# Cross-attention levels turned by crossbar DMA transposes instead of TensorE transposes, with a third score buffer

## The chip, the cores and the metric

One core of a Trainium2 chip. Its engines run side by side, each through its own queue of instructions in order, and wait for each other on semaphores: TensorE (PE, with its weight loads PEld), VectorE (DVE), ScalarE (ACT), GpSimd (POOL) and SyncE (SP), which issues the DMAs. The metric is the device time of one execution in microseconds (us).

## The reference, cut to what matters

A decoder layer over x of shape 4 x 256 x 256: causal self-attention, cross-attention on a context of 4 x 256 rows, and a gated FFN with ternary weights. The change lies in the cross-attention, in which all 1024 rows of x attend to all 1024 rows of the context, in 16 heads of 16 columns:

```python
q = (x @ Wq + bq).reshape(1, B * N, H, hd)
kv = (cond @ Wkv + bkv).reshape(1, -1, 2, H, hd)
...
q = _fq_sym(q, axis=-1)
k = _fq_sym(k, axis=-1)
v = _fq_sym(v, axis=2)
attn = jnp.einsum('bhqd,bhkd->bhqk', q, k)
attn = jax.nn.softmax(attn.astype(jnp.float32), axis=-1)
attn = _fq_unsigned(attn, axis=-1)
out = jnp.einsum('bhqk,bhkd->bhqd', attn, v)
```

`_fq_unsigned` rounds each row of the softmax to 256 levels between 0 and its maximum. So the kernel needs no softmax as such: exp(score - maximum) x 255, rounded to an integer, is the level, and the row's sum divides the result at the end.

## The kernel before

The 1024 rows of x are T = 8 tiles of 128. The cross-attention runs over NX = 128 heads in order: head number n is head h of tile t, with t, h = divmod(n, 16). For one head:

- x_scores (PE) multiplies the head's query rows (96 x 128, the key split into three parts) with all 1024 keys, into one of two score buffers of two PSUM banks each, `ps_x[n % 2]`. It waits until the exp of head n - 2 has read the buffer.
- x_max (DVE) takes the row maximum, x_bias (POOL) makes a bias of it, and x_exp (ACT) writes the levels, 128 rows x 1024 keys as 16-bit integers, and their sum.
- x_turn (PE) transposes the levels in eight blocks of 128 x 128 into PSUM (`ps_y`, banks 0 and 1), and a copy turns the integers into bf16 in `levelsT`: levT_copy on DVE for five heads in eight, levT_copy_act on ACT for three (`ON_ACT`).
- x_pv (PE) multiplies the turned levels with the value levels, eight products into bank 2, XLAG = 4 heads behind the scores.

Each engine's order is written out by hand: the four loops over n in the program (on POOL, ACT, DVE and PE) say at which h of a tile its other work stands. That work is of two kinds. For the tile before: z_recip and z_out (DVE: result over row sums), z_scale (POOL), zT and zT_copy (turned by PE through bank 3, copied by ACT), y2 and add_y2 (projection and residual), and for every pair of tiles the third norm, ln3_stats, ln3_pow, x3_norm, x3, x3_hi and x3_low. For the tile after: the second norm, its transposes xT2, the product q, its quantisation, and the transposes qs0 and qs1, which ACT copies into `q_rows` (q_rows_copy, two halves). PE's items of these kinds (`MISC`) share bank 3: each waits until the one before has been read (misc_free). DVE, ACT and POOL have nothing to do in this stage beyond this. The self-attention ahead of it uses a ring of banks 0, 1 and 3 for its products; the FFN follows it.

SP has issued its last load (context, wkv, bkv) long before the cross-attention starts, and then waits for the outputs of the FFN.

Of the kernel before, what the change touches and what calls it, by code (L numbers as in the profile page):

```python
# [32 lines left out]
F32 = mybir.dt.float32  # L33
# [10 lines left out]
def build(nc, ctx, x, ctx_2048, Wq, Wk, Wv, Wo, gq, gk, xWq, xbq, xWkv, xbkv, xWp, xbp, w1, w3, w2, out):  # L44
# [143 lines left out]

    levels = sb("levels", [P, 3, T * P], U16)
    levelsT = sb("levelsT", [P, 4, T * P], BF16)  # L190
    z = sb("z", [P, D], F32)
# [16 lines left out]

    big = [pb(f"big{i}", [P, 2, 512], F32) for i in range(2)]
    bank = [pb(f"bank{i}", [P, 512], F32) for i in range(4)]  # L210
    ps_s = [big[0][:, 0, :], big[0][:, 1, :], big[1][:, 0, :]]
# [75 lines left out]
    levels_ready = sem("levels_ready")  # L287
    levels_turned = sem("levels_turned")
    copied_by_dve = sem("copied_by_dve")
    copied_by_act = sem("copied_by_act")  # L290
    xpv_done = sem("xpv_done")
# [114 lines left out]
    NX = T * XH  # L406
    ON_ACT = (0, 3, 6)

    def copied_wait(eng, n):

        a = sum(1 for m in range(n + 1) if m % 8 in ON_ACT)
        if n % 8 in ON_ACT:
            eng.wait_ge(copied_by_act, a)
        else:
            eng.wait_ge(copied_by_dve, n + 1 - a)
    ps_x = [big[0], big[1]]
    ps_y = [bank[0], bank[1]]
    ps_z = bank[2]
    ps_m = bank[3]
    XLAG = 4  # L420

    MISC = {1: "xT2", 3: "q", 6: "zT", 8: "y2", 11: "qs0", 14: "qs1"}

    def misc_at(t, h):

        if h == 15 and t in (2, 4, 6):
            return ("x3", t // 2 - 1)
        if h not in MISC:
            return None  # L430
        k = MISC[h]
        tt = t - 1 if k in ("zT", "y2") else t + 1
        return (k, tt) if 0 <= tt < T else None
# [42 lines left out]
    def _(sp):  # L476
# [25 lines left out]
        sp.dma_start(ctx_sb[:, :, :], ctx_2048.rearrange("b (q p) d -> p (b q) d", p=P)).then_inc(lx["ctx"], 16)  # L502
        sp.dma_start(bkv_sb[:, :], xbkv.rearrange("(a n) -> a n", a=1).to_broadcast([P, 2 * D])).then_inc(lx["bkv"], 16)
        for t in range(T):
            sp.wait_ge(out_ready, t + 1)
            sp.dma_start(outr[:, t, :], x_sb[:, t, :]).then_inc(out_stored, 16)
# [3 lines left out]
    def _(pool):  # L510
# [144 lines left out]
        for n in range(NX):  # L655
            t, h = divmod(n, XH)
            x_bias(n)
            if h == 13 and t + 2 < T:
                ln2_pow(t + 2)
            if h == 3 and t:  # L660
                z_scale(t - 1)
            if h == 7:
                add_bp(t)
            if h == 13 and t in (2, 4, 6):
                ln3_pow(t // 2 - 1)

# [14 lines left out]
    def _(act):  # L681
# [184 lines left out]
        def x_exp(n):  # L866

            t, h = divmod(n, XH)
            act.wait_ge(xbias_ready, n + 1)
            if n >= 3:  # L870
                act.wait_ge(levels_turned, n - 2)
            if h == 0 and t >= 2:
                act.wait_ge(z_ready, t - 1)
            act.activation(levels[:, n % 3, :], ps_x[n % 2][:, :, :].rearrange("p a b -> p (a b)"), ACT.Exp,  # L874
                           bias=xbias[:, n % 4, :], scale=xq_scale[:, t % 2, h:h + 1],
                           accum_out=xsum[:, t % 2, h:h + 1]).then_inc(levels_ready, 1)

        def levT_copy_act(n):

            act.wait_ge(levels_turned, n + 1)  # L880
            if n >= 4:
                act.wait_ge(xpv_done, n - 3)
            act.activation(levelsT[:, n % 4, :], ps_y[n % 2][:, :].bitcast(U16), ACT.Copy).then_inc(copied_by_act, 1)  # L883

# [5 lines left out]

        for n in range(NX + 2):
            t, h = divmod(n, XH)
            if n >= 2 and (n - 2) % 8 in ON_ACT:
                levT_copy_act(n - 2)
            if n < NX:
                x_exp(n)
            if n < NX:
                if h == 1 and t + 1 < T:
                    x2T_copy(t + 1)
                if h == 6 and t:  # L900
                    zT_copy(t - 1)
                if h in (11, 14) and t + 1 < T:
                    q_rows_copy(t + 1, (h - 11) // 3)
                if h == 15 and t in (2, 4, 6):
                    x3_hi(t // 2 - 1)

# [27 lines left out]
    def _(dve):  # L934
# [277 lines left out]
        def x_max(n):  # L1212

            dve.wait_ge(xscores_ready, n + 1)
            if n >= 4:
                dve.wait_ge(xbias_ready, n - 3)
            dve.tensor_reduce(xmax[:, n % 4, :], ps_x[n % 2][:, :, :].rearrange("p a b -> p (a b)"), AX.X, ALU.max,  # L1217
                              negate=True).then_inc(xmax_ready, 1)
# [95 lines left out]

        def levT_copy(n):

            dve.wait_ge(levels_turned, n + 1)
            if n >= 4:
                dve.wait_ge(xpv_done, n - 3)
            dve.tensor_copy(levelsT[:, n % 4, :], ps_y[n % 2][:, :].bitcast(U16)).then_inc(copied_by_dve, 1)  # L1320

        def z_recip(t):
# [47 lines left out]
        PREP = {0: (ln2_c,), 5: (q_bias, q_amax), 6: (q_scales,), 8: (q_div,), 10: (q_round,)}  # L1370
        for n in range(NX + 2):
            t, h = divmod(n, XH)
            if n < NX:
                if n >= 2:
                    x_max(n)
                if h == 3 and t:
                    z_out(t - 1)
            if n >= 2 and (n - 2) % 8 not in ON_ACT:
                levT_copy(n - 2)
            if n < NX:  # L1380
                if h in PREP and t + 1 < T:
                    for step in PREP[h]:
                        step(t + 1)
                if h == 2 and t:
                    z_recip(t - 1)
                if h == 10 and t:
                    add_y2(t - 1)
                if h == 13 and t + 2 < T:
                    ln2_a(t + 2)
                    ln2_b(t + 2)  # L1390
                if t in (2, 4, 6):
                    if h == 12:
                        ln3_stats(t // 2 - 1)
                    if h == 14:
                        x3_norm(t // 2 - 1)
                if h == 0 and t in (3, 5, 7):
                    x3_low((t - 3) // 2)

# [34 lines left out]
    def _(pe):  # L1434
# [221 lines left out]
        def x_scores(n):  # L1656

            t, h = divmod(n, XH)
            if n >= 2:
                pe.wait_ge(levels_ready, n - 1)  # L1660
            if h == 0:
                pe.wait_ge(q_rows_ready, 2 * (t + 1))
            if n == 0:

                pe.wait_ge(k_rows_ready, T)
                pe.wait_ge(exp_done, NU)
                pe.wait_ge(pT_ready, NU)
            for c in range(2):
                ins = pe.matmul(ps_x[n % 2][:, c, :], q_rows[:, t % 2, h, :], k_rows[:, h // 2, c * 512:(c + 1) * 512], start=True, stop=True)  # L1669
            ins.then_inc(xscores_ready, 1)  # L1670
# [35 lines left out]

        def x_turn(n):

            if n == 0:

                pe.wait_ge(x1_ready, T)
            pe.wait_ge(levels_ready, n + 1)
            if n >= 2:
                copied_wait(pe, n - 2)
            dst = ps_y[n % 2][:, :].bitcast(BF16)
            for k in range(T):
                ins = pe.transpose(dst[:, k * P:(k + 1) * P], levels[:, n % 3, k * P:(k + 1) * P].bitcast(BF16), identB[:, :])  # L1717
            ins.then_inc(levels_turned, 1)

        def x_pv(n):  # L1720

            t, h = divmod(n, XH)
            copied_wait(pe, n)
            if n == 0:
# [3 lines left out]
            for k in range(T):  # L1728
                ins = pe.matmul(ps_z[:, h * XD:(h + 1) * XD], levelsT[:, n % 4, k * P:(k + 1) * P], v_levels[:, k, h * XD:(h + 1) * XD],  # L1729
                                start=(k == 0), stop=(k == T - 1))  # L1730
            ins.then_inc(xpv_done, 1)

        for n in range(NX + XLAG):
# [3 lines left out]
            if n >= XLAG:  # L1737
                x_pv(n - XLAG)
            if 2 <= n < NX + 2:
                x_turn(n - 2)  # L1740
            if n < NX and misc_at(t, h):
# [3 lines left out]
        def hidden(m):  # L1745
# [4 lines left out]
            if m == 0:  # L1750

                pe.wait_ge(levels_ready, NX)
                copied_wait(pe, NX - 2)
                copied_wait(pe, NX - 1)
            if m >= 3:
# [54 lines left out]
```

## Time and profile before

| | us |
|---|---|
| median of three runs | 606.22 |
| lowest and highest | 604.71, 612.0 |
| profiled execution, span | 607.5 |
| PE, DVE, ACT, POOL busy | 490.4, 470.2, 452.0, 195.7 |

The span runs from the first to the last instruction of the profiled execution. The page gives no time around it; the execution's own time is taken as its span, 1.3 us over the median of the three runs. Busy times are sums over the whole span; what a change in the cross-attention is worth is read in its own stretch, some 300 to 563 us.

### The profile page before, as it was taken

What the parts mean: (1) busy time and instruction counts of PE and PEld (TensorE: products, weight loads), DVE (VectorE), ACT (ScalarE), POOL (GpSimd) and SP (SyncE); (2) the same over time, 40 slices, a digit from 0 to 9 for tenths busy, and PEclk for the clock granted to TensorE, in tenths of its full rate; (3) what the DMA queues carried; (4) which work ended last, traced back from release to release, by engine and by line L of the source; (5) the groups of instructions that cost most, each with busy time, mean ns of one, the idle gap of its engine ahead of it and who ended that gap; (6) DMA issues with size and microseconds to landing.
All of it is one profiled execution on the core that took longest, in us unless ns stands there. A gap on an engine that the chain in (4) does not pass through costs nothing.

```text
span 607.5 us, 14324 instructions
## 1 busy us (share of the span) xinstructions
PE 490.4 (81%) x5046; PEld 366.7 (60%) x5046; DVE 470.2 (77%) x888; ACT 452.0 (74%) x1164; POOL 195.7 (32%) x359
## 2 busy tenths in 40 slices
PE   3788998989889989876877877787776777886887
PEld 1566885889679957665555555555545555555445
DVE  5678858685768576877688999989898989987654
ACT  5598977587859756766179898888888888888432
POOL 2345545155415444453111221212221212121333
PEclk9999999999999989999689899979998989878799
DMA  8640000000000300000000000000000000000001
GB/s 276 192 140 2 2 2 1 2 3 1 2 1 2 122 2 2 2 2 0 1 1 3 2 1 1 2 2 2 1 2 1 1 3 2 2 1 2 1 19 52
DMA packets 10246, 12.97 MB, mean 21 GB/s; under 512 B 748, under 2 KB 8000, under 8 KB 10176
## 3 DMA queue, kind: packets, MB, share of 16 engines
q1 hardware_dynamic: 10176, 12.06, 6.1%
q8 instruction: 41, 0.67, 0.5%
q14 instruction: 29, 0.24, 0.1%
HBM read 11.01 MB, written 1.05 MB: 20 GB/s over the span
## 4 chain that ended last, share of the span: by engine, by line
PE 34%; issue 31%; DVE 14%; ACT 10%; POOL 9%; DMA 1%; POOLq 0%; DVEq 0%; SPq 0%; ACTq 0%
PE bank L1443 7%; PE bank L1513 6%; POOL xbias L633 4%; PE bank L1556 4%; ACT levels L874 3%; PE big L1761 2%; PE big L1528 2%; PE big L1543 2%; PE big L1669 2%; DVE xmax L1217 2%; PE bank L1620 2%; DVE pT_lo L1028 2%; PE bank L1500 1%; PE bank L1777 1%; PE bank L1717 1%
## 5 line engine op out<-in xcount | busy, mean ns | idle before, releaser
L874 ACT ACTIVATE levels<-big,xbias,xq_scale 128x1024 uint16<-128x1024 f32 x128 | 154.1, 1204 | 40.3 <-POOL xbias L633 38.8
L1217 DVE TENSOR_REDUCE xmax<-big 128x1 f32<-128x1024 f32 x128 | 156.2, 1222 | 25.2 <-PE big L1669 24.0
L1669 PE MATMUL big<-q_parts,q_rows 96*128 96x512 bf16 x256 | 84.2, 414 | 57.1 <-ACT levels L874 51.4
L633 POOL TENSOR_SCALAR xbias<-xmax,xq_scale 128x1 f32<-128x1 f32 x128 | 37.0, 289 | 207.0 <-DVE xmax L1217 201.8
L1717 PE MATMUL bank<-identB,levels 128*128 128x128 bf16 x1024 | 84.8, 230 | 0.7 <-ACT levels L874 0.7
L562 POOL TENSOR_TENSOR probs<-probs,rsum 128x256 f32<-128x256 f32 (+1 forms) x64 | 53.0, 828 | 96.4 <-DVE rsum L1019 96.3
L1729 PEld LDWEIGHTS bank<-xnT_hi,levelsT 128*128 128x128 bf16 x1024 | 46.0, 99 | 34.2 <-issue 7.1
L759 ACT ACTIVATE probs<-big,ebias,rq 128x128 f32<-128x128 f32 (+1 forms) x128 | 64.7, 519 | 2.3 <-DVE ebias L1011 2.1
L1669 PEld LDWEIGHTS big<-q_parts,q_rows 96*128 96x128 bf16 x256 | 16.8, 102 | 80.5 <-ACT levels L874 73.2
L1717 PEld LDWEIGHTS bank<-identB,levels 128*128 128x128 bf16 x1024 | 64.0, 103 | 1.5 <-ACT levels L874 0.8
L1320 DVE CAST levelsT<-bank 128x1024 bf16<-128x1024 uint16 x80 | 54.5, 681 | 2.2 <-PE bank L1717 2.2
L883 ACT ACTIVATE levelsT<-bank 128x1024 bf16<-128x1024 uint16 x48 | 48.8, 1016 | 4.6 <-PE bank L1717 4.6
L779 ACT ACTIVATE oT_hi<-bank 128x256 f16<-128x256 f32 x64 | 25.2, 393 | 29.2 <-PE bank L1556 29.2
L1729 PE MATMUL bank<-xnT_hi,levelsT 128*128 128x16 bf16 x1024 | 45.7, 171 | 0.5 <-DVE levelsT L1320 0.5
L1556 PE MATMUL bank<-pT_hi,v_hi 128*128 128x256 f16 x96 | 27.1, 282 | 23.3 <-DVE pT_lo L1028 23.0
L1528 PE MATMUL big<-kT_hi,q_parts 128*128 128x128 f16 (+1 forms) x256 | 45.7, 246 | 0.0
L1028 DVE SCALAR_TENSOR_TENSOR pT_lo<-big,pT_hi 128x256 f16<-128x256 f32 (+1 forms) x64 | 35.3, 552 | 3.4 <-ACT pT_hi L771 3.0
L1443 PE MATMUL bank<-xnT_hi,w_hi 128*128 128x256 f16 x128 | 34.9, 273 | 3.1 <-DVE v_lo L1060 2.3
L1001 DVE TENSOR_REDUCE negmax<-big 128x2 f32<-128x256 f32 (+1 forms) x64 | 35.2, 550 | 1.6 <-PE big L1530 1.3
L716 ACT ACTIVATE bank<-bank 128x128 f32<-128x128 f32 x128 | 35.8, 294 | 0.1
L1513 PE MATMUL bank<-wo_hi,oT_hi 128*128 128x256 f16 x128 | 35.8, 280 | 0.0
L1513 PE MATMUL bank<-wo_lo,oT_hi 128*128 128x256 f16 x128 | 35.7, 279 | 0.0
(195 smaller groups left out, 1280.6 us busy)
## 6 DMA issues: line engine op xcount, KB each, us to landing
stage<-in_L_attn_Wq SPq DMA_DIRECT2D x4, 512.0 KB, 7.8
q_parts<-in_L_attn_Wo SPq DMA_DIRECT2D x1, 2048.0 KB, 15.7
stage<-in_L_ffn_w SPq DMA_DIRECT2D x2, 640.0 KB
ctx_sb<-in_ctx SPq DMA_DIRECT2D x1, 1024.0 KB, 6.1
out<-x_sb SPq DMA_DIRECT2D x8, 128.0 KB, 1.7
x_sb<-in_x SPq DMA_DIRECT2D x1, 768.0 KB, 10.6
stage<-in_L_ffn_w SPq DMA_DIRECT2D x1, 682.0 KB, 6.8
stage<-in_L_attn_Wk SPq DMA_DIRECT2D x1, 512.0 KB, 4.0
```

Of the source, the lines that this page charges most:

```text
L562: pool.tensor_tensor(p, p, rsum[:, s % 4, :].unsqueeze(2).to_broadcast([P, 2, K]), ALU.mult).then_inc(probs_ready, 1)
L633: pool.tensor_scalar(xbias[:, n % 4, :], xmax[:, n % 4, :], xq_scale[:, t % 2, h:h + 1], LN255, ALU.mult, ALU.add).then_inc(xbias_ready, 1)
L759: ins = act.activation(probs[:, s % 4, i, 0:K], ps_s[s % 3][:, i * K:(i + 1) * K], ACT.Exp, bias=ebias[:, s % 4, i:i + 1], scale=rq[:, b % ...
L874: act.activation(levels[:, n % 3, :], ps_x[n % 2][:, :, :].rearrange("p a b -> p (a b)"), ACT.Exp, bias=xbias[:, n % 4, :], scale=xq_scale ...
L1217: dve.tensor_reduce(xmax[:, n % 4, :], ps_x[n % 2][:, :, :].rearrange("p a b -> p (a b)"), AX.X, ALU.max, negate=True).then_inc(xmax_ready, 1)
L1320: dve.tensor_copy(levelsT[:, n % 4, :], ps_y[n % 2][:, :].bitcast(U16)).then_inc(copied_by_dve, 1)
L1443: ins = pe.matmul(out_ap, a[:, k, lhs_cols], c[:, k, rhs_cols], start=(n == 0), stop=(n == 3 * KT - 1))
L1513: ins = pe.matmul(ring_of(it)[:, 0:D], o[:, h, qt * P:(qt + 1) * P], w[:, h, :], start=(h == 0 and o is oT_hi and w is wo_hi), stop=(h == ...
L1528: pe.matmul(o, q_parts[:, b % 2, c, h, qt * P:(qt + 1) * P], k[:, b % 2, h // REP, 0:K], start=(c == 0 and k is kT_hi), stop=(c == 1))
L1669: ins = pe.matmul(ps_x[n % 2][:, c, :], q_rows[:, t % 2, h, :], k_rows[:, h // 2, c * 512:(c + 1) * 512], start=True, stop=True)
L1717: ins = pe.transpose(dst[:, k * P:(k + 1) * P], levels[:, n % 3, k * P:(k + 1) * P].bitcast(BF16), identB[:, :])
L1729: ins = pe.matmul(ps_z[:, h * XD:(h + 1) * XD], levelsT[:, n % 4, k * P:(k + 1) * P], v_levels[:, k, h * XD:(h + 1) * XD], start=(k == 0), ...
```

## The change

The levels are turned by DMA. Behind the context's loads SP's queue gets 128 `dma_start_transpose`, one per head: each waits for the head's levels, and for the values product of eight heads before to have read the slot, and writes the eight 128 x 128 blocks turned into `levelsT`, still as 16-bit integers. PE reads these bit patterns as fp16 weights: the integer i is the fp16 number i x 2^-24, and z_out multiplies by LEVEL = 2^24. The transposes on PE, their two PSUM banks and the copies on DVE and ACT go. The two banks become a third score buffer, so that scores wait for the exp of three heads before. There are four level buffers in place of three and eight turned ones in place of four, both in the memory of `stage`, where weights lay before. x_exp waits for the turn of head n - 4, x_pv for the turn of its own head, now XLAG = 6 heads behind the scores. z_out, zT, y2, qs0 and the third norm's items move to other places of the tile.

```diff
-    levels = sb("levels", [P, 3, T * P], U16)
-    levelsT = sb("levelsT", [P, 4, T * P], BF16)
+    LV, LT = 4, 8
+    levels = stage[:, 0:LV * T * P // 2].bitcast(U16).rearrange("p (l k) -> p l k", l=LV)
+    levelsT = stage[:, LV * T * P // 2:(LV + LT) * T * P // 2].bitcast(U16).rearrange("p (l k q) -> p l k q", l=LT, k=T)
...
-    big = [pb(f"big{i}", [P, 2, 512], F32) for i in range(2)]
-    bank = [pb(f"bank{i}", [P, 512], F32) for i in range(4)]
+    big = [pb(f"big{i}", [P, 2, 512], F32) for i in range(3)]
+    bank = [big[2][:, 0, :], big[2][:, 1, :]] + [pb(f"bank{i}", [P, 512], F32) for i in (2, 3)]
...
-    ps_x = [big[0], big[1]]
-    ps_y = [bank[0], bank[1]]
+    def turned_wait(eng, n):
+
+        eng.wait_ge(levels_turned[n % LT], 16 * (n // LT + 1))
+    NXB = 3
+    ps_x = big
...
-    XLAG = 4
+    XLAG = 6
+    LEVEL = 2.0 ** 24
-    MISC = {1: "xT2", 3: "q", 6: "zT", 8: "y2", 11: "qs0", 14: "qs1"}
+    MISC = {1: "xT2", 3: "q", 8: "zT", 11: "y2", 12: "qs0", 14: "qs1"}
...
-        if h == 15 and t in (2, 4, 6):
-            return ("x3", t // 2 - 1)
+        if h == 6 and t in (3, 5, 7):
+            return ("x3", (t - 3) // 2)
...
+        for n in range(NX):
+            sp.wait_ge(levels_ready, n + 1)
+            if n >= LT:
+                sp.wait_ge(xpv_done, n - LT + 1)
+            sp.dma_start_transpose(levelsT[:, n % LT, :, :], levels[:, n % LV, :]).then_inc(levels_turned[n % LT], 16)
...
-            if n >= 3:
-                act.wait_ge(levels_turned, n - 2)
+            if n >= LV:
+                turned_wait(act, n - LV)
...
-            act.activation(levels[:, n % 3, :], ps_x[n % 2][:, :, :].rearrange("p a b -> p (a b)"), ACT.Exp,
+            act.activation(levels[:, n % LV, :], ps_x[n % NXB][:, :, :].rearrange("p a b -> p (a b)"), ACT.Exp,
...
-        def levT_copy_act(n):
...
+            if h == 6 and t in (3, 5, 7):
+                x3_hi((t - 3) // 2)
+            if h == 8 and t:
+                zT_copy(t - 1)
+            if h in (12, 14) and t + 1 < T:
+                q_rows_copy(t + 1, (h - 12) // 2)
...
-        def levT_copy(n):
...
-            dve.tensor_tensor(heads(z[:, :]), heads(ps_z[:, 0:D]), xsum_inv[:, :].unsqueeze(2).to_broadcast([P, XH, XD]),
-                              ALU.mult).then_inc(z_ready, 1)
+            dve.scalar_tensor_tensor(heads(z[:, :]), heads(ps_z[:, 0:D]), LEVEL,
+                                     xsum_inv[:, :].unsqueeze(2).to_broadcast([P, XH, XD]), ALU.mult, ALU.mult).then_inc(z_ready, 1)
...
+            if n >= 2:
+                x_max(n)
+            if h == 2 and t:
+                z_recip(t - 1)
+            if h == 6 and t:
+                z_out(t - 1)
+            if h in PREP and t + 1 < T:
+                for step in PREP[h]:
+                    step(t + 1)
+            if t in (3, 5, 7):
+                if h == 2:
+                    ln3_stats((t - 3) // 2)
+                if h == 5:
+                    x3_norm((t - 3) // 2)
+                if h == 8:
+                    x3_low((t - 3) // 2)
...
+            if h == 11 and t:
+                add_y2(t - 1)
...
-            if n >= 2:
-                pe.wait_ge(levels_ready, n - 1)
+            if n >= NXB:
+                pe.wait_ge(levels_ready, n - NXB + 1)
+            if n == 2:
+
+                for i in (0, 1):
+                    kind, k = [it for it in order if ring_of(it) is bank[i]][-1]
+                    pe.wait_ge(read_by[kind], k + (2 if kind == "qs1" else 1))
...
-        def x_turn(n):
...
-            copied_wait(pe, n)
+            turned_wait(pe, n)
...
-                ins = pe.matmul(ps_z[:, h * XD:(h + 1) * XD], levelsT[:, n % 4, k * P:(k + 1) * P], v_levels[:, k, h * XD:(h + 1) * XD],
+                ins = pe.matmul(ps_z[:, h * XD:(h + 1) * XD], levelsT[:, n % LT, k, :].bitcast(F16), v_levels[:, k, h * XD:(h + 1) * XD],
```

## Rows read from the trace of the kernel before

**Rows 1.** The page's slices: busy tenths in 40 equal slices, and GB/s.

```profile
DVE  5678858685768576877688999989898989987654
GB/s 276 192 140 2 2 2 1 2 3 1 2 1 2 122 2 2 2 2 0 1 1 3 2 1 1 2 2 2 1 2 1 1 3 2 2 1 2 1 19 52
```

**Rows 2.** Timeline (start, duration) at the first exp, the last, and the FFN.

```profile
302.91 1.21 ACT L874 ACTIVATE levels<-big,xbias,xq_scale 128x1024 uint16<-128x1024 f32 x1 [8.74 <-POOL xbias L633]
...
559.94 1.20 ACT L874 ACTIVATE levels<-big,xbias,xq_scale 128x1024 uint16<-128x1024 f32 x1 [0.80 <-POOL xbias L633]
...
563.34 0.59 PE L1761 MATMUL big<-x3hi,w1T 128*128 128x512 f16 x1
```

**Rows 3.** Windows over the stage, 303 to 561 us: first of eight, and sum.

```profile
core 0: us, PE busy (x) PEld busy (x) DVE busy (x) ACT busy (x) POOL busy (x), PEclk, DMA share, GB/s
303.00:335.00 32.00, 22.92 (x278) 16.01 (x279) 27.30 (x38) 27.32 (x41) 5.99 (x18) 0.91 0.01 2
...
sum 258.00, PE 196.47 PEld 136.78 DVE 230.74 ACT 221.84 POOL 53.05; mean PE 24.56 PEld 17.10 DVE 28.84 ACT 27.73 POOL 6.63
```

**Rows 4.** The page's costliest groups: busy us, mean ns, idle time before, releaser.

```profile
L874 ACT ACTIVATE levels<-big,xbias,xq_scale 128x1024 uint16<-128x1024 f32 x128 | 154.1, 1204 | 40.3 <-POOL xbias L633 38.8
L1217 DVE TENSOR_REDUCE xmax<-big 128x1 f32<-128x1024 f32 x128 | 156.2, 1222 | 25.2 <-PE big L1669 24.0
...
L1717 PE MATMUL bank<-identB,levels 128*128 128x128 bf16 x1024 | 84.8, 230 | 0.7 <-ACT levels L874 0.7
...
L1320 DVE CAST levelsT<-bank 128x1024 bf16<-128x1024 uint16 x80 | 54.5, 681 | 2.2 <-PE bank L1717 2.2
L883 ACT ACTIVATE levelsT<-bank 128x1024 bf16<-128x1024 uint16 x48 | 48.8, 1016 | 4.6 <-PE bank L1717 4.6
```

**Rows 5.** Groups by line from 300 to 560 us, columns as in rows 4.

```profile
L1729 PEld LDWEIGHTS bank<-xnT_hi,levelsT 128*128 128x128 bf16 x1000 | 45.1, 98 | 33.4 <-issue 7.1
...
L822 ACT ACTIVATE q_rows<-bank 96x1024 bf16<-96x1024 bf16 x14 | 14.1, 1005 | 0.0
...
L1513 PEld LDWEIGHTS bank<-wo_lo,oT_hi 128*128 128x128 f16 x7 | 0.7, 98 | 0.1
```

**Rows 6.** Timeline of one trip of the score loop, with a z_out in it.

```profile
369.98 0.60 PE L1669 MATMUL big<-q_parts,q_rows 96*128 96x512 bf16 x2
...
370.62 1.23 DVE L1217 TENSOR_REDUCE xmax<-big 128x1 f32<-128x1024 f32 x1
...
371.77 0.41 DVE L1333 TENSOR_TENSOR z<-bank,xsum_inv 128x256 f32<-128x256 f32 x1
...
372.25 1.20 ACT L874 ACTIVATE levels<-big,xbias,xq_scale 128x1024 uint16<-128x1024 f32 x1
...
373.59 0.11 PEld L1669 LDWEIGHTS big<-q_parts,q_rows 96*128 96x128 bf16 x2 [0.15 <-ACT levels L874]
```

**Rows 7.** Waits from 302 to 562 us: total us, times, longest.

```profile
PE big L1669 <- ACT levels L874: 51.4, 89, 1.3
ACT levels L874 <- POOL xbias L633: 38.8, 58, 8.7
```

**Rows 8.** Timeline around the change from one tile to the next.

```profile
394.27 1.02 PE L1669 MATMUL big<-q_parts,q_rows 96*128 96x512 bf16 x2 [0.92 <-ACT levels L874]
...
397.21 1.12 PE L1589 MATMUL bank<-identF,x3n 128*128 128x128 f32 x4 [0.86 <-ACT q_rows L822]
...
399.22 1.23 DVE L1217 TENSOR_REDUCE xmax<-big 128x1 f32<-128x1024 f32 x1 [1.84 <-PE big L1669]
```

**Rows 9.** Windows, 394 to 399 us, columns as in rows 3.

```profile
394.00:399.00 5.00, 3.88 (x25) 2.45 (x26) 3.38 (x6) 4.20 (x8) 1.09 (x3) 0.53 0.01 3
```

**Rows 10.** The page's DMA queues, and issues: KB each, median us to landing.

```profile
q1 hardware_dynamic: 10176, 12.06, 6.1%
...
ctx_sb<-in_ctx SPq DMA_DIRECT2D x1, 1024.0 KB, 6.1
...
x_sb<-in_x SPq DMA_DIRECT2D x1, 256.0 KB, 2.8
xwq_sb<-in_L_xattn_Wq SPq DMA_DIRECT2D x1, 256.0 KB, 7.9
```

More of the change, by code:

```diff
@@ L287, in build @@
     levels_ready = sem("levels_ready")
-    levels_turned = sem("levels_turned")
-    copied_by_dve = sem("copied_by_dve")
-    copied_by_act = sem("copied_by_act")
+    levels_turned = [sem(f"levels_turned{i}") for i in range(LT)]
     xpv_done = sem("xpv_done")
@@ L406, in build @@
     NX = T * XH
[L407 to L415, printed above, removed]
-    ps_x = [big[0], big[1]]
-    ps_y = [bank[0], bank[1]]
+    def turned_wait(eng, n):
+        eng.wait_ge(levels_turned[n % LT], 16 * (n // LT + 1))
+    NXB = 3
+    ps_x = big
     ps_z = bank[2]
     ps_m = bank[3]
-    XLAG = 4
-    MISC = {1: "xT2", 3: "q", 6: "zT", 8: "y2", 11: "qs0", 14: "qs1"}
+    XLAG = 6
+    LEVEL = 2.0 ** 24
+    MISC = {1: "xT2", 3: "q", 8: "zT", 11: "y2", 12: "qs0", 14: "qs1"}
     def misc_at(t, h):
-        if h == 15 and t in (2, 4, 6):
-            return ("x3", t // 2 - 1)
+        if h == 6 and t in (3, 5, 7):
+            return ("x3", (t - 3) // 2)
         if h not in MISC:
@@ L659, in _ @@
                 ln2_pow(t + 2)
-            if h == 3 and t:
+            if h == 4 and t in (3, 5, 7):
+                ln3_pow((t - 3) // 2)
+            if h == 7 and t:
                 z_scale(t - 1)
-            if h == 7:
+            if h == 9:
                 add_bp(t)
-            if h == 13 and t in (2, 4, 6):
-                ln3_pow(t // 2 - 1)
         def g_lo(m):
@@ L869, in x_exp @@
             act.wait_ge(xbias_ready, n + 1)
-            if n >= 3:
-                act.wait_ge(levels_turned, n - 2)
+            if n >= LV:
+                turned_wait(act, n - LV)
             if h == 0 and t >= 2:
                 act.wait_ge(z_ready, t - 1)
-            act.activation(levels[:, n % 3, :], ps_x[n % 2][:, :, :].rearrange("p a b -> p (a b)"), ACT.Exp,
+            act.activation(levels[:, n % LV, :], ps_x[n % NXB][:, :, :].rearrange("p a b -> p (a b)"), ACT.Exp,
                            bias=xbias[:, n % 4, :], scale=xq_scale[:, t % 2, h:h + 1],
                            accum_out=xsum[:, t % 2, h:h + 1]).then_inc(levels_ready, 1)
-        def levT_copy_act(n):
[L880 to L883, printed above, removed]
         def x3_hi(p):
@@ L889, in x3_hi @@
                            ACT.Copy).then_inc(x3_hi_ready, 1)
-        for n in range(NX + 2):
+        for n in range(NX):
             t, h = divmod(n, XH)
[L893 to L905, printed above, removed]
+            x_exp(n)
+            if h == 1 and t + 1 < T:
+                x2T_copy(t + 1)
+            if h == 6 and t in (3, 5, 7):
[4 more added lines that the diff above has]
+                q_rows_copy(t + 1, (h - 12) // 2)
         def gate(m):
@@ L1216, in x_max @@
                 dve.wait_ge(xbias_ready, n - 3)
-            dve.tensor_reduce(xmax[:, n % 4, :], ps_x[n % 2][:, :, :].rearrange("p a b -> p (a b)"), AX.X, ALU.max,
+            dve.tensor_reduce(xmax[:, n % 4, :], ps_x[n % NXB][:, :, :].rearrange("p a b -> p (a b)"), AX.X, ALU.max,
                               negate=True).then_inc(xmax_ready, 1)
@@ L1312, in _ @@
                 x_norm((b + 2) * QT + s % UNITS - (UNITS - 2))
-        def levT_copy(n):
[L1317 to L1320, printed above, removed]
         def z_recip(t):
@@ L1370, in _ @@
         PREP = {0: (ln2_c,), 5: (q_bias, q_amax), 6: (q_scales,), 8: (q_div,), 10: (q_round,)}
-        for n in range(NX + 2):
+        for n in range(NX):
             t, h = divmod(n, XH)
-            if n < NX:
-                if n >= 2:
[L1375 to L1396, printed above, removed]
-                    x3_low((t - 3) // 2)
+            if n >= 2:
[13 more added lines that the diff above has]
+                if h == 8:
+                    x3_low((t - 3) // 2)
+            if h == 13 and t + 2 < T:
+                ln2_a(t + 2)
+                ln2_b(t + 2)
+            if h == 11 and t:
+                add_y2(t - 1)
         def g_product(m):
@@ L1658, in x_scores @@
             t, h = divmod(n, XH)
-            if n >= 2:
-                pe.wait_ge(levels_ready, n - 1)
+            if n >= NXB:
[4 more added lines that the diff above has]
+                    pe.wait_ge(read_by[kind], k + (2 if kind == "qs1" else 1))
             if h == 0:
@@ L1668, in x_scores @@
             for c in range(2):
-                ins = pe.matmul(ps_x[n % 2][:, c, :], q_rows[:, t % 2, h, :], k_rows[:, h // 2, c * 512:(c + 1) * 512], start=True, stop=True)
+                ins = pe.matmul(ps_x[n % NXB][:, c, :], q_rows[:, t % 2, h, :], k_rows[:, h // 2, c * 512:(c + 1) * 512], start=True, stop=True)
             ins.then_inc(xscores_ready, 1)
@@ L1704, in _ @@
                 item(it)
-        def x_turn(n):
[L1709 to L1718, printed above, removed]
         def x_pv(n):
             t, h = divmod(n, XH)
-            copied_wait(pe, n)
+            turned_wait(pe, n)
             if n == 0:
@@ L1738, in _ @@
                 x_pv(n - XLAG)
-            if 2 <= n < NX + 2:
-                x_turn(n - 2)
             if n < NX and misc_at(t, h):
@@ L1752, in hidden @@
                 pe.wait_ge(levels_ready, NX)
-                copied_wait(pe, NX - 2)
-                copied_wait(pe, NX - 1)
             if m >= 3:
```

## The prediction

> **What bounds the kernel now.** I read the page's slices first: from slice 21 to 37 (some 300 to 560 us) DVE stands at 8 and 9 tenths, and the DMA engines move 1 to 3 GB/s [rows 1]. This is the cross-attention loop of 128 heads (8 tiles of 16). Its first exp starts at 302.91 and its last at 559.94 us [rows 2], so a head takes 257.0 / 127 = 2.02 us. Only this stretch can change.
>
> Next, the windows over the stage: in 258 us DVE is busy for 230.7, ACT for 221.8, PE for 196.5 [rows 3]. DVE is idle for just 27.3 us. The costliest groups say with what: DVE takes 128 maxima (156.2 us) and 80 casts of turned levels (54.5); ACT 128 exps (154.1), 48 copies of turned levels (48.8) and 14 copies of query rows (14.1); PE 1024 transposes (84.8) [rows 4, 5].
>
> Then one pass of the score loop in the timeline. Scores start at 369.98, the maximum at 370.62, the exp (behind the bias on POOL) at 372.25, and the next scores in the same buffer at 373.59 [rows 6]: a trip of 3.61 us. With two buffers a head cannot take less than 1.81 us. That, and a DVE with 230.7 / 128 = 1.80 us of work per head, stand side by side, and each disturbance of either pushes the head to 2.02. The waits agree: PE waits for the exp (51.4 us), ACT for the bias (38.8), DVE for the scores (24.0) [rows 4, 7]. No single engine waits for nothing, so taking work off DVE alone, or adding a buffer alone, would each gain little; the change does both.
>
> **What the change removes.** The 80 casts on DVE leave it 230.7 - 54.5 = 176.2 us; the 48 copies on ACT leave it 221.8 - 48.8 = 173.0; the 1024 transposes leave PE about 196.5 - 84.8 = 112 [rows 3, 4]. The third score buffer brings the trip's bound to 3.61 / 3 = 1.20 us per head. DVE is then the floor: 176.2 / 128 = 1.38 us per head.
>
> **What stays on top of that floor.** DVE had 27.3 us of idle time; I ask where it would idle in the new order, with the durations of [rows 4 to 6, 8].
>
> The first scores of a tile need the second copy of its query rows, which ACT makes behind the exp of head 14. Counted from the end of DVE's maximum 14: the maximum of 15 ends at about 1.22, the exp of 14 at 0.40 + 1.20 = 1.60, the copy at 2.60, and scores and hand-over take 0.64, so DVE's next maximum starts at 3.24. DVE is idle for 2.0 us, in 7 tiles 14 us. A look at this place today: after that copy the next maximum waited 1.84 us for its scores [rows 8].
>
> z_out moves to h == 6, and in PE's queue the values of the next tile's first head wait for it, with the scores of head 7 behind them. Scores 6 start at 0, their maximum ends at 1.87, z_out at 2.3, the values and the next scores let DVE go on at 3.15; q_scales fills some of it, leaving 0.4 us, times 7 = 3. In three tiles the x3 transposes stand there too, 1.12 us [rows 8], another 3 together.
>
> zT (h == 8) in three tiles waits until x3_low has read bank 3: 1.1 us each, 3. qs1 waits at h == 14 for the first copy of query rows, about 0.5, and add_y2 for its product, 0.25; times 7, 5.
>
> The sum is 28 us: as much idle time as today, from other places. 176.2 + 28 = 204, and 3 for filling the three buffers and the longer lag: a stage of 207 us in place of 258, 51 less.
>
> **The end.** Today the last exp ends at 561.13 and the FFN's first product starts at 563.34, behind copy and values [rows 2]. Now a transfer stands between them. A plain load of 256 KB took 2.8 us from issue to landing [rows 10]; with the values behind it, 3.3 instead of 2.2 us. I add 1.
>
> **The transposes themselves.** The trace of before shows none, nor any SBUF-to-SBUF transfer; 128 of 128x1024 two-byte elements, 256 KB each, are added on SP's queue. Per turn: from below, the best slice moved 276 GB/s [rows 1], 0.95 us. From above, packets: queue 1 took 10176 of them in 6.1% of 16 engines x 607.5 us [rows 10], 58 ns each; if a turn breaks its rows into 256-byte pieces, 1024 packets cost 1024 x 58 / 16 = 3.7 us. Between, by plain loads: 1024 KB landed in 6.1 us and 256 KB in 2.8 [rows 10], so 768 KB more cost 3.3, or 1.1 us per 256 KB. I take 1.1, since the source rows are 2 KB and contiguous, as in those loads. 128 x 1.1 = 141 us lie under the 207 us of the loop. Neither end allows a gain by itself.
>
> Latency has two covers. The exp of head n waits for turn n - 4, since there are four level buffers: at 207 / 128 = 1.62 us per head there are 4 x 1.62 - 1.2 = 5.3 us for a turn. And x_pv(n - 6), with the next scores queued behind it on PE, leaves about 4.9. A landing of 2.8 us costs nothing in either. SP's queue holds nothing else from the context loads to the outputs, whose waits stand behind the turns; they come after the FFN.
>
> Free edits: z_out takes the factor 2^24 into the one instruction that it is (0.41 us) [rows 6]; weights load in fp16 as fast as in bf16, 98 ns each [rows 5]. The third buffer is banks 0 and 1, so scores 2 wait for the last reader of these, add_x1 of the last tile; it stands on DVE ahead of the maximum of 2 in either kernel, so I price that at nothing, and at one trip of 3.61 us if I err.
>
> **Sum.** Span 607.5 - 51 + 1 = 557.5. The page gives no time around the span; the three runs have their median, 606.22, 1.3 us under it. So 556 us.
>
> **Rivals.** *Late turns* (slower). If a turn lands as late as the 256 KB load of xwq did in a filled queue, 7.9 us [rows 10], the exp's wait for turn n - 4 takes the place of the waits removed: (1.2 + 7.9) / 4 = 2.28 us per head, a stage of 291, and 640 us. It costs something from 5.3 us (or from 1.62 us of queue time per turn), cancels the gain at 6.9 (or 2.02), and is a loss beyond. For it: the rows of the crossbar are missing. Against: the queue is empty but for the turns. Chance 0.20 for 607 to 680 us, a quarter of it within 2%; 0.12 for a partial loss, 565 to 607, two thirds of it still faster by over 2%.
>
> *Turns cut small* (slower). 3.7 us per turn by packets: 128 x 3.7 = 474 us, and 824 us. 0.10 for all beyond 680. For it: no row shows how a turn is cut. Against: loads of 2 KB rows are not. The Trainium skill's count of one push per tile, above, would fall into this case or into a partial loss, by the size of its tile.
>
> *A slower TensorE.* With the transposes gone PE does less, and its clock may fall. In 394 to 399 us it was granted 0.53, so for the most part the 1.2 GHz level [rows 9]; scores took 1.02 us instead of 0.60 [rows 6, 8]. A trip of 4.0 us over three buffers is 1.34 us, still under DVE's share, but each of the some 28 stalls above (4 kinds in 7 tiles) holds such a step: 28 x 0.42 = 12 us, a little more with the other products, 13, so 570. Chance 0.08. The first eighth of the stage today was granted 0.91 [rows 3]. "TensorE: Matmul & The Clock Gate", Part 4, says that transposes don't count as PE work for the gate; by that rule their removal would take nothing away.
>
> **How the numbers follow.** The forecast (545 to 567) has 0.50, the slower clock 0.08, partial loss 0.12, late turns 0.20, small pieces 0.10. Leaving out the last, a third of the late turns (above 650) and a little below 543, where fewer of the 28 us stay, the range is 543 to 650. About 2% is what a measurement of this kernel can tell from no change. Faster: 0.50 + 0.08 + 0.08 = 0.66; same: 0.04 + 0.05 = 0.09; slower: 0.15 + 0.10 = 0.25.
>
> **What the profile after would show.** Right: 128 transposes on SP's queue landing within 5 us; DVE over 80% busy in a stage of about 207 us; the exps 1.6 us apart on average, with gaps at tile changes and at h == 6 to 8. Wrong: the exp or x_pv waiting for DMA in most heads, an even pitch set by the turns, or PE's rows at 1.0 us throughout.

## The result, and the profile after

The changed kernel takes 601.27 us (median of four runs), the kernel before 606.0: a ratio of 0.9891, 95% interval 0.9853 to 0.993. That is 1.1% faster where 8% was forecast: clear of no change by its interval, but less than the 2% that the forecast took as the least that tells. The range was 543 to 650 with a likeliest case of 556. The profiled execution has a span of 598.8 us in a run of 601.28.

First the stage. The exps of the changed kernel in its timeline (start, duration), and the FFN's first product:

```profile
303.89 1.21 ACT L873 ACTIVATE stage<-big,xbias,xq_scale 128x1024 uint16<-128x1024 f32 x1 [9.94 <-POOL xbias L632]
...
548.98 1.20 ACT L873 ACTIVATE stage<-big,xbias,xq_scale 128x1024 uint16<-128x1024 f32 x1 [0.20 <-POOL xbias L632]
...
553.97 0.59 PE L1726 MATMUL big<-x3hi,w1T 128*128 128x512 f16 x1
```

From the start of the first exp to that of the last it is 245.1 us, 1.93 per head; it was 257.0 [rows 2], and 207 was forecast. The stage gave 11.9 us, not 51. It began 1.0 us later, and from the last exp (its start, here and below) to the end of the span it is now 49.8 us instead of 47.6, so the spans differ by 8.7. (The medians of the times differ by 4.7 only, and each span is that of one execution, so a few us of these 11.9 may not be the change's. In the runs below the first exp lies between 299.8 and 303.9 us with nothing changed ahead of it. So the stage's own length is compared from here on, next to the timed ratio.)

The page's slices of the changed kernel answer to [rows 1]:

```profile
DVE  5778858685768576795688786877687776775644
PEclk9999999999999988999775676765566666756889
```

Two things stand here. DVE stands at 6 to 8 tenths in the stage (slices 21 to 36): it is idle for a quarter of it and is not the bound. And TensorE was granted 5 to 7 tenths of its clock from slice 20 to slice 37. The DMA engines are 0.75 busy from 340 to 500 us (the second of the windows further down), so the turns are no small thing.

The page's group of the scores products (busy us, mean ns, idle before, releaser; in the kernel before a product took 414 ns on average), then the waits of the stage, answering to [rows 7]:

```profile
L1651 PE MATMUL big<-q_parts,q_rows 96*128 96x512 bf16 x256 | 118.1, 562 | 18.9 <-ACT q_rows L821 12.4
```

```profile
DVE xmax L1205 <- PE big L1651: 60.0, 50, 2.3
PE bank L1698 <- DVE z L1314: 22.3, 7, 3.9
...
PE bank L1560 <- ACT q_rows L821: 12.6, 7, 2.0
PE big L1651 <- ACT q_rows L821: 12.4, 7, 2.1
```

DVE now waits 60.0 us for scores (24.0 before), and a scores product takes 562 ns on average. PE in turn waits 22.3 us in 7 places for z_out and 25.0 in 14 for query rows. So the work that left DVE and ACT came back as waits for PE. PE has two fifths fewer products from 340 to 500 us (948 instead of 1550), but its busy time there fell only from 121.02 to 112.08 us, while DVE's fell from 145.33 to 117.78 (the first two windows further down).

The turns, in the view of their line (issue times in ns; issue to landing in us) and in the page's DMA part:

```profile
L502 SPq DMA_TRANSPOSE stage<-stage x128: 1231/1252/2501, 305.2 to 550.5; - x128
...
DMA to landing us min/median/max: 3.0/3.2/4.9
```

```profile
q1 hardware_dynamic: 145344, 45.63, 37.8%
```

A turn lands 3.2 us after its issue (median) and never later than 4.9. That is within the 4.9 to 5.3 us that the forecast had allowed.

### The profile page after: what moved, and what is told of

It reads as the page before. It is cut to its first block, busy times and chain, and to the rows that moved or that the text cites. A ratio compares the mean times of both kernels' runs of the same rounds, so it can differ in the third digit from the quotient of the medians.

```text
span 598.8 us, 12144 instructions
## 1 busy us (share of the span) xinstructions
PE 467.6 (78%) x4022; PEld 329.2 (55%) x4022; DVE 420.6 (70%) x808; ACT 408.5 (68%) x1116; POOL 195.5 (33%) x359
## 2 busy tenths in 40 slices
DMA packets 145405, 46.39 MB, mean 77 GB/s; under 512 B 135916, under 2 KB 143168, under 8 KB 145344
## 3 DMA queue, kind: packets, MB, share of 16 engines
q1 hardware_dynamic: 145344, 45.63, 37.8%
## 4 chain that ended last, share of the span: by engine, by line
PE 35%; issue 31%; DVE 14%; POOL 9%; ACT 7%; DMA 2%; POOLq 0%; DVEq 0%; SPq 0%; ACTq 0%
PE big L1490 6%; PE big L1420 5%; POOL xbias L632 4%; PE bank L1533 4%; PE big L1726 3%; PE big L1651 3%; DVE xmax L1205 2%; PE big L1505 2%; PE big L1520 2%; PE bank L1420 2%; DVE pT_lo L1016 2%; PE bank L1742 2%; PE bank L1597 1%; ACT probs L758 1%; PE big L1477 1%
## 5 line engine op out<-in xcount | busy, mean ns | idle before, releaser
L873 ACT ACTIVATE stage<-big,xbias,xq_scale 128x1024 uint16<-128x1024 f32 x128 | 153.7, 1202 | 76.3 <-POOL xbias L632 75.0
L1651 PE MATMUL big<-q_parts,q_rows 96*128 96x512 bf16 x256 | 118.1, 562 | 18.9 <-ACT q_rows L821 12.4
L1698 PEld LDWEIGHTS bank<-xnT_hi,stage 128*128 128x128 f16 x1024 | 53.7, 110 | 86.5 <-issue 75.7
L1698 PE MATMUL bank<-xnT_hi,stage 128*128 128x16 bf16 x1024 | 49.7, 177 | 26.8 <-DVE z L1314 22.3
L529 POOL TENSOR_TENSOR rq<-q_ms,minus_half 128x4 f32<-128x4 f32 x32 | 32.3, 1009 | 2.7
L770 ACT ACTIVATE pT_hi<-big 128x256 f16<-128x256 f32 (+1 forms) x64 | 32.3, 504 | 1.1 <-PE big L1520 0.5
L1520 PE MATMUL big<-identF,probs 128*128 128x128 f32 x192 | 32.0, 276 | 0.0
L1505 PE MATMUL big<-kT_lo,q_parts 128*128 128x128 f16 (+1 forms) x128 | 31.6, 247 | 0.0
L1490 PE MATMUL big<-wo_hi,oT_hi 128*128 128x256 f16 x112 | 30.5, 273 | 0.0
L1490 PE MATMUL big<-wo_hi,oT_lo 128*128 128x256 f16 x112 | 30.5, 273 | 0.0
## 6 DMA issues: line engine op xcount, KB each, us to landing
q_parts<-in_L_attn_Wo SPq DMA_DIRECT2D x1, 2048.0 KB, 15.7
x_sb<-in_x SPq DMA_DIRECT2D x1, 768.0 KB, 10.6
```

Source lines behind the costliest of these rows:

```text
L873: act.activation(levels[:, n % LV, :], ps_x[n % NXB][:, :, :].rearrange("p a b -> p (a b)"), ACT.Exp, bias=xbias[:, n % 4, :], scale=xq_sc ...
L1490: ins = pe.matmul(ring_of(it)[:, 0:D], o[:, h, qt * P:(qt + 1) * P], w[:, h, :], start=(h == 0 and o is oT_hi and w is wo_hi), stop=(h == ...
L1505: pe.matmul(o, q_parts[:, b % 2, c, h, qt * P:(qt + 1) * P], k[:, b % 2, h // REP, 0:K], start=(c == 0 and k is kT_hi), stop=(c == 1))
L1520: ins = pe.transpose(ps_t[:, o:o + P], probs[:, s % 4, i, kb * P:(kb + 1) * P], identF[:, :])
L1651: ins = pe.matmul(ps_x[n % NXB][:, c, :], q_rows[:, t % 2, h, :], k_rows[:, h // 2, c * 512:(c + 1) * 512], start=True, stop=True)
```

## The experiments

Three theories stood after the result. *Order*: PE's queue is in order and now waits in new places. *Clock*: TensorE, with less to do, runs slower. *Turns*: the transfers are late or disturb the stage. Each kernel was timed against the kernel before on the same chip; the table at the end of the section has them all.

**Plain products as filler.** Behind x_pv in PE's loop, into columns of bank 2 that nothing reads:

```diff
+            if 2 <= n < NX:
+                for j in range(T):
+                    pe.matmul(bank[2][:, 256:384], identB[:, :], identB[:, :], start=True, stop=True)
```

> The changed kernel with eight plain 128x128 products per head added on PE behind the values product, of a constant tile, into a part of bank 2 that nothing reads. Theory 'clock': the gain went to a TensorE that falls to 1.2 GHz for want of work (granted 0.57 to 0.66 in the stage, a scores product pair 1.01 us instead of 0.60), so the granted clock comes back over 0.85, and the stage falls from 245 to about 215 us: 570 us although PE has more to do. Rival 'order': PE's in-order waits (for z_out, the query rows, x3_low) took the gain at any clock; the clock may rise but the time stays within 1% of 601 or rises by the 0.5 us per head that the products cost. Rival 'turns': nothing changes, 600 us.

Measured: 0.9785 (0.976 to 0.9809), a stage of 238.4 us. More work on PE made the kernel faster, which only the clock theory says, and the granted clock rose from 0.64 to 0.88. But it took 6.7 us off the stage, not 30, so the clock is not all.

**z_out one head earlier.**

```diff
-            if h == 6 and t:
+            if h == 5 and t:
                 z_out(t - 1)
```

> The changed kernel with z_out one head earlier (h == 5 instead of 6), so that PE's values product of a tile's first head finds bank 2 free. Theory 'order': PE waited 22.3 us for z_out in 7 tiles, and the gap between the maxima of heads 6 and 7 is 3.4 us instead of about 1.6, so some 1.5 us per tile come back: 590 us. Theory 'clock': the wait only moves; under 4 us, 598 or more. Theory 'turns': no change.

Measured: 0.969 (0.9663 to 0.9717), 588.74 us, a stage of 235.5. One moved instruction gives 9.6 us in the stage, 1.4 per tile, as the order theory says; the clock stayed low (0.62).

**No turns.** The SP loop goes, the levels get eight buffers, and x_pv reads them as they are:

```diff
-            sp.dma_start_transpose(levelsT[:, n % LT, :, :], levels[:, n % LV, :]).then_inc(levels_turned[n % LT], 16)
...
-            turned_wait(pe, n)
+            pe.wait_ge(levels_ready, n + 1)
...
-levelsT[:, n % LT, k, :].bitcast(F16)
+levels[:, n % LV, k * P:(k + 1) * P].bitcast(F16)
```

> The changed kernel without the 128 DMA transposes: the values product reads the levels unturned (its result is not the attention's), from eight level buffers, and waits for the exp alone. Leaves out the turning. Theory 'turns': the transfers slow the stage, by their landing or by their traffic to SBUF, so 20 us or more come back, 580 or less. Theories 'clock' and 'order': only the last transfer's landing ahead of the FFN goes, 2 to 4 us; 597 to 600.

Measured: 0.98 (0.9765 to 0.9836), a stage of 246.2 us against 245.1 with turns. The turns cost the stage nothing that shows in the profile. From the last exp to the end of the span it is 46.9 us instead of 49.8. That is about half of the gain in time (0.9891 to 0.98, some 5.5 us). The time of 595.34 us is 2 below the 597 to 600 of the other two theories, and the profiled execution is the slowest of its four runs (598.54 us), so some 3 us in the stage can't be excluded, though not the 20 of the turns theory.

**Two score buffers.**

```diff
-    NXB = 3
+    NXB = 2
```

> The changed kernel with two score buffers instead of three. The forecast's step says that a trip of 3.6 to 4.0 us over two buffers is 1.8 to 2.0 us per head plus stalls: a stage of 265 us or more, 622 or more. Rival: the third buffer is worth nothing beside the stalls, within 1% of 601.

Measured: 1.0464 (1.0423 to 1.0505), 636.13 us, a stage of 282.0. The third buffer is worth 37 us of the changed kernel. In this order, turning by DMA without it is slower than the kernel before.

**Filler and early z_out together.** Both edits; no filler at h == 5.

> The changed kernel with both: z_out a head earlier, and the eight plain products per head on PE (but none at h == 5, where z_out reads bank 2). If clock and order are two separate losses, their gains in the stage add: 245.1 - 9.6 - 6.7 = 229 us, 3.6% to 4.0% below the kernel before. If the wait for z_out was long only because the slow clock made it so, or the clock fell only because of that wait, the two overlap: no better than the earlier z_out alone, 3.1% below.

Measured: 0.9633 (0.9589 to 0.9677), a stage of 231.3. The two gains add to 13.8 of 16.3 us: two losses, with a little overlap.

**The order, further.**

```diff
-    MISC = {1: "xT2", 3: "q", 8: "zT", 11: "y2", 12: "qs0", 14: "qs1"}
+    MISC = {1: "xT2", 3: "q", 8: "zT", 10: "y2", 11: "qs0", 13: "qs1"}
...
-        PREP = {0: (ln2_c,), 5: (q_bias, q_amax), 6: (q_scales,), 8: (q_div,), 10: (q_round,)}
+        PREP = {0: (ln2_c,), 4: (q_bias, q_amax), 5: (q_scales,), 7: (q_div,), 9: (q_round,)}
```

with z_out at 5, z_scale at 6, the third norm's items and the copies of query rows one head earlier on their engines.

> The changed kernel with z_out a head earlier and four more steps moved forward by one head each, so that fewer items of PE's queue wait: z_scale to h == 6, the third norm's chain (ln3_pow 3, x3_norm 4, x3 5, x3_low 7), y2 and add_y2 to 10, the query rows qs0 and qs1 to 11 and 13, with their preparation one head earlier. No work is added or left out. Theory 'order': PE's waits for the query rows (22 us in the run with z_out alone) and for bank 3 shrink, 8 to 12 us off that run's stage of 235.5: 4.5% to 5% below the kernel before. Theory 'clock': the waits are filled by slow products; within 0.7% of the run with z_out alone.

Measured: 0.9514 (0.9471 to 0.9557), 577.95 us, a stage of 223.7: 11.8 us below that with z_out alone, at the upper end of what order promised. The granted clock was 0.68, little above the 0.64 of the changed kernel: fewer waits alone don't bring it back. Not every move was a gain: DVE waits 7.9 us for y2 (add_y2, 7 places) where it waited 2.0 in the changed kernel.

**The order and the filler.** The reordered kernel with the eight products per head (none at h == 5).

> The reordered kernel and the eight products per head (none at h == 5). If clock and order add: the clock over 0.9, a stage of some 217 us, 6% below the kernel before; that would be close to the forecast's 207. If the products' own time on PE (0.5 us per head) is now the bound: no better than the reordered kernel.

Measured: 0.9275 (0.9218 to 0.9332), 562.45 us, a stage of 206.8, the 207 that was forecast and 10 less than the expectation's 217. The filler gives 16.9 us here and gave 6.7 in the unordered kernel. Where the 6.7 lost the rest stands in the waits by place, in the next section.

**Transposes as filler.** In the changed kernel, instead of the plain products:

```diff
+                    pe.transpose(bank[2][:, 256:320].bitcast(BF16), identB[:, :], identB[:, :])
```

> The changed kernel with eight TensorE transposes per head of a constant tile in place of the eight plain products. Tests a rule of the Trainium skill (page TensorE: Matmul & The Clock Gate, Part 4: transposes don't count as PE work). By the rule the granted clock stays at 0.57 to 0.66 in the stage and the added work costs time: 601 us or more. If the clock asks only for instructions, it rises over 0.85 as with plain products, and the time is that of the plain products within 1%, 2.2% below the kernel before.

Measured: 0.9803 (0.9757 to 0.9849), a stage of 242.0, and the clock came back to 0.85. The time is the plain products' within its interval. The windows from 340 to 500 us, one line each of the kernel before, the changed kernel, that with plain products, that with transposes, that reordered, and that reordered with products (behind the window's length stand the busy times and counts of PE, PEld, DVE, ACT and POOL, then the granted clock and the DMA engines' share):

```profile
340.00:500.00 160.00, 121.02 (x1550) 83.81 (x1549) 145.33 (x214) 137.75 (x208) 34.30 (x96) 0.95 0.01 2
```

```profile
340.00:500.00 160.00, 112.08 (x948) 65.54 (x948) 117.78 (x168) 114.30 (x183) 34.52 (x97) 0.64 0.75 132
```

```profile
340.00:500.00 160.00, 126.21 (x1641) 95.27 (x1642) 122.35 (x174) 118.47 (x190) 36.13 (x101) 0.88 0.79 139
```

```profile
340.00:500.00 160.00, 127.67 (x1624) 95.68 (x1625) 119.54 (x170) 115.55 (x184) 34.66 (x98) 0.85 0.80 137
```

```profile
340.00:500.00 160.00, 123.03 (x1060) 73.62 (x1059) 129.23 (x179) 126.95 (x204) 38.03 (x107) 0.68 0.85 146
```

```profile
340.00:500.00 160.00, 134.50 (x1879) 100.22 (x1876) 140.86 (x197) 135.72 (x220) 41.81 (x117) 0.97 0.97 160
```

**Reordered, with filler, without turns.** The edits of the run without turns on the kernel above.

> The reordered kernel with the eight products per head, without the 128 DMA transposes: the values product reads the levels unturned, so the turning is left out. In the reordered kernel the DMA engines' busy share is 0.94 to 1.04 in most of the stage. Theory 'turns bound it now': the stage falls from 207 us to 195 or less, 9% or more below the kernel before. Rival 'PE's and DVE's order bound it': within 1% of the same kernel with turns, 6.5% to 8% below.

Measured: 0.917 (0.9128 to 0.9211), a stage of 208.5 against 206.8. Although the DMA engines are 0.97 busy with turns, they don't bound the stage; the gain that the turns account for is again behind it (44.9 us from the last exp to the end, instead of 49.6). The expectation's second case (6.5% to 8%) missed the 8.3% by a little; it had not counted that end.

**Every head turned twice.**

```diff
+            sp.dma_start_transpose(spare_turned[:, n % LV, :, :], levels[:, n % LV, :]).then_inc(spare_sem[n % LV], 16)
```

> The changed kernel with every head's levels turned twice, the second time into memory that is free until the FFN; the level buffer is released after both. Adds 128 transfers and nothing else. It measures the disputed cost: the forecast put 1.1 us of queue time on a turn, which would give 256 x 1.1 = 282 us of stage, 640 us. The shortest distance of two turns in the changed kernel is 1.3 us and its DMA engines are 0.75 busy at 1.93 us per head, so 1.3 to 1.5 us per turn: a stage of 333 to 384, 690 to 740 us.

Measured: 1.1767 (1.1727 to 1.1807), 715.44 us, a stage of 355.8. Its turns stand back to back in SP's timeline:

```profile
304.16 1.36 SPq L504 DMA_TRANSPOSE stage<-stage  x1
305.55 1.33 SPq L507 DMA_TRANSPOSE g_hi_sb<-stage  x1
```

355.8 / 127 = 2.80 us per head, 1.40 per turn, with the DMA engines fully busy (a share of 1.04 from 340 to 640 us). That is the price that the trace of before could not show.

**Half the filler.** Four products per head in the reordered kernel.

> The reordered kernel with four products per head instead of eight (none at h == 5). Theory 'clock': what counts is the granted clock; if four hold it over 0.9, they give the same time as eight or up to 5 us less, 7.2% to 8% below the kernel before. If the clock falls back to 0.7, the time lies halfway to the reordered kernel without products, 6% below.

Measured: 0.921 (0.9178 to 0.9243), 559.67 us, a stage of 206.6 at a clock of 0.91. By its median it is the fastest of the versions that leave nothing out, ahead of both kernels; its interval overlaps that with eight products.

All of them (stage: first exp's start to last exp's start; clock: granted, 340 to 500 us; wait: DVE for scores in the stage, us):

| kernel | ratio to before | stage | clock | wait |
|---|---|---|---|---|
| before | 1 | 257.0 | 0.95 | 24.0 |
| changed | 0.9891 | 245.1 | 0.64 | 60.0 |
| products as filler | 0.9785 | 238.4 | 0.88 | 54.0 |
| z_out earlier | 0.969 | 235.5 | 0.62 | 49.7 |
| no turns | 0.98 | 246.2 | 0.59 | 60.5 |
| two buffers | 1.0464 | 282.0 | 0.57 | 88.8 |
| filler and z_out earlier | 0.9633 | 231.3 | 0.88 | 45.0 |
| reordered | 0.9514 | 223.7 | 0.68 | 31.8 |
| reordered, eight products | 0.9275 | 206.8 | 0.97 | 20.8 |
| transposes as filler | 0.9803 | 242.0 | 0.85 | 56.9 |
| reordered, eight products, no turns | 0.917 | 208.5 | 0.96 | 21.5 |
| every head turned twice | 1.1767 | 355.8 | 0.53 (340 to 640 us) | 156.1 |
| reordered, four products | 0.921 | 206.6 | 0.91 | 20.9 |

## Why the prediction was wrong

The step that failed is "what stays on top of that floor": 28 us of idle time for DVE. DVE waited 60.0 us for scores alone. Two causes account for the gap of 38 us to the forecast stage, and each was taken out in turn: the order in PE's queue, 245.1 - 223.7 = 21.4 us, and TensorE's clock, 223.7 - 206.8 = 16.9. With both gone the stage is 206.8. The split depends on which goes first: with the clock mended first it is 6.7 for the clock and 31.6 for the order.

The trace says at which head of a tile DVE waited for scores (us, summed over the tiles from DVE's wait ahead of each maximum; six places and the rest):

| ahead of the maximum of head | behind PE's | forecast | changed | products as filler | z_out earlier | reordered | reordered, eight products |
|---|---|---|---|---|---|---|---|
| 0 | query rows, second copy | 14 | 12.3 | 12.2 | 10.0 | 3.2 | 3.9 |
| 2 | xT2 | none | 5.0 | 5.8 | 4.4 | 4.8 | 1.0 |
| 4 | q | none | 10.6 | 4.8 | 10.4 | 10.8 | 6.7 |
| 7 | values, after z_out; x3 | 3 + 3 | 10.8 | 15.7 | 1.0 | 0.0 | 1.8 |
| 9 | zT | 3 | 10.5 | 6.0 | 10.5 | 1.8 | 1.0 |
| 15 | qs1 | 3.5 | 8.3 | 4.9 | 9.9 | 0.0 | 0.0 |
| all others | | none | 2.5 | 4.6 | 3.5 | 11.2 | 6.4 |
| sum | | | 60.0 | 54.0 | 49.7 | 31.8 | 20.8 |

(In the reordered kernels qs1 stands a head earlier; its wait is among the others there.)

The start of a tile was priced well (14 against 12.3), and so was the wait for y2 (1.75 against 2.0, not in the table). z_out, zT and qs1 were priced at little over half of what they took, or less. xT2 and q, 15.6 us together (5.5 before), stand in no term of the forecast: they were put at nothing without a reason, and the 10.8 us behind q are the largest wait that the new order leaves. With z_out one head earlier its own place falls from 10.8 to 1.0 and no other gains as much. The products as filler shorten the waits behind q, zT and qs1 by 13.7 us, but the one behind z_out grows by 4.9; that is part of why the clock alone gave so little.

*The order.* The forecast followed each wait from the scores: "scores 6 start at 0, their maximum ends at 1.87, z_out at 2.3". That holds only if DVE is free when the scores come. The timeline of the changed kernel at such a place:

```profile
337.76 2.36 DVE L1205 TENSOR_REDUCE xmax<-big 128x1 f32<-128x1024 f32 x2 [1.97 <-PE big L1651]
...
338.74 0.59 PE L1651 MATMUL big<-q_parts,q_rows 96*128 96x512 bf16 x2
...
340.03 0.41 DVE L1168 TENSOR_TENSOR xnT_lo<-bank,bq_sb 128x256 f32<-128x256 f32 x1
...
340.48 0.42 DVE L1173 TENSOR_REDUCE xq_absmax<-xnT_lo 128x16 f32<-128x256 f32 x1
...
340.91 1.23 DVE L1205 TENSOR_REDUCE xmax<-big 128x1 f32<-128x1024 f32 x1
...
342.05 0.42 DVE L1314 SCALAR_TENSOR_TENSOR z<-bank,xsum_inv 128x256 f32<-128x256 f32 x1
...
342.61 0.36 PE L1698 MATMUL bank<-xnT_hi,stage 128*128 128x16 bf16 x8 [3.28 <-DVE z L1314]
342.83 1.01 PE L1651 MATMUL big<-q_parts,q_rows 96*128 96x512 bf16 x2
```

DVE waited 1.97 us for scores 4, which came late behind q, and takes the maxima of heads 4 and 5 from 337.76 on. Scores 6 start at 338.74, but DVE still has these maxima, q_bias and q_amax ahead of them, and takes them at 340.91. z_out ends at 342.47, PE has waited 3.28 us, and scores 7 start 4.09 us after scores 6, where 2.5 had been reckoned. With the third buffer PE was ahead of DVE by scores 5 and 6; its wait for a late step of DVE used up that lead, and DVE then waited 1.10 us for scores 7. That q_bias and q_amax stand at h == 5 was known; that DVE would come to scores 6 a head late was not reckoned. The other places were not followed in such detail, and the moves of the reordered kernel were not tried one by one: moving them together gave 11.8 us where the forecast had 3 + 5 us for zT, qs1 and add_y2, and 14 for the query rows, which the new order shortens only in part.

*The clock.* "A slower TensorE" was a rival with a chance of 0.08. It was there: 0.64 of the clock was granted, so most of the time the 1.2 GHz level, and scores took 1.01 us where they took 0.60. Its price was 13 us, and the runs give 16.9 in the reordered kernel and 6.7 in the changed one, so the size was near; its chance was wrong, and it should not have stood as an alternative to the forecast but as a part of it. Transposes do count in these runs: with transposes of a constant tile put back the clock rose from 0.64 to 0.85, with plain products to 0.88. So the 1024 transposes that went had, at least in the main, held the clock up (0.95 before). The forecast had leant on the Trainium skill there ("TensorE: Matmul & The Clock Gate", Part 4: transposes don't count as PE-busy in the same way); the measurement says otherwise.

The forecast's own signs show it: DVE was busy for 74% of the stage (181.5 of 245.1 us), not over 80%, and scores stood at 1.0 us in most places (a product took 562 ns on average, 414 before), one of the signs of being wrong. That 601 us lies inside the range of 543 to 650 is no credit to the mechanism: the part above 567 was kept for late turns, which were not late, and for a slow clock priced at 570 by itself, which is less than half of the loss.

What held:

- The floor, nearly. DVE is busy for 181.5 us in the changed kernel's stage and for 181.0 in that of the reordered one with filler, 5 us over the 176.2 forecast. That the latter stage meets the 207 within 1 us is in part luck: its idle time, 25.8 us, is 5 under the 28 + 3 forecast.
- The third buffer: without it 282.0 us, and the forecast's trip of 4.0 us at the slow clock over two buffers, 2.0 us per head, makes 256 before stalls.
- Turns hidden: without them the stage is 246.2 us against 245.1, and from 303 to 548 us the changed kernel's trace puts no engine's wait down to a turn. *Late turns* and *turns cut small* are refuted as causes.

Terms that were mis-sized without harm:

- A turn takes 1.40 us of the queue, not 1.1. It is cut as the upper bound had it: (145344 - 10176) / 128 = 1056 packets per turn. But a small packet is cheaper than the 58 ns taken from larger ones: (37.8% of 16 x 598.8 - 6.1% of 16 x 607.5) / 135168 = 22.4 ns, and 1056 x 22.4 / 16 = 1.48 us. At the forecast pace of 1.62 us per head that just fits, which was luck.
- The end: 2.2 us more than before, not 1; the runs without turns put the turns' share of it at 3 to 5. (From the end of the last exp to the FFN's first product it is 3.8 us, where 3.3 had been forecast.)
- The 1.3 us taken off the span: the changed kernel's run is 2.5 us longer than its span, so that correction had the wrong sign.

The sequencer's 32 cycles per tile in "DMA: Bandwidth & Descriptors" (Trainium skill) would have been 1.7 us a turn for 64 tiles and 3.4 for 128. The trace has 1.25 us for an issue (median) and 1.40 per turn in a full queue: both estimates are too high.

## What to carry to other kernels

When work is taken off several engines, ask which queue is then the chain, and walk it at the pace of the engine that it waits for: a step that it waits for must be counted behind all that its engine still has ahead of it. A deeper buffer pays less where an in-order wait makes its producer fall back in step; here it paid 37 us even so. And work taken from TensorE can slow what stays on it: look at the granted clock as a cost of the removal.

## What the runs showed of the hardware that was not expected

- Useless work on TensorE made the kernel faster: four products per head raised the granted clock from 0.68 to 0.91 and shortened the stage from 223.7 to 206.6 us; eight gave no more (206.8).
- Transposes held TensorE's clock nearly as plain products did (0.85 and 0.88, against 0.64 with neither).
- A DMA transpose of 128x1024 two-byte elements from SBUF to SBUF was cut into 1056 packets, landed in 3.2 us (median), and in a full queue took 1.40 us. With the DMA engines 0.97 busy with such turns, the engines' own work was not slowed that the runs could tell: a stage of 206.8 us with turns and 208.5 without, an exp of 1203 ns in both, a maximum of 1218 and 1217 ns.
